# First layer's recurrence: a second pairwise add on GpSimd, a two-term add on VectorE, squares of the keys on ScalarE

### Which function is being tuned?

```python
k = k / (jnp.linalg.norm(k, axis=-1, keepdims=True) + 1e-06)
beta = jax.nn.sigmoid(x @ Wbeta + bbeta)[..., None]
def _step(Sm, inputs):
    q_t, k_t, v_t, beta_t = inputs
    Sk = jnp.einsum('bhde,bhe->bhd', Sm, k_t)
    delta = v_t - Sk
    Sm = Sm + beta_t[..., None] * jnp.einsum('bhd,bhe->bhde', delta, k_t)
    o_t = jnp.einsum('bhde,bhe->bhd', Sm, q_t)
    return (Sm, o_t)
```

### What does the change do?

The squares of the keys move from POOL to ACT, where they stand ahead of the evacuations of the tile after. `halve` gets a second addition, of four terms to two, on POOL. `outputs` on DVE adds the last two terms instead of reducing four. A new semaphore `summed` orders the two.

```diff
+            def squares(a):
+                act.wait_ge(turned, a + 1)
+                nc.scalar.activation(sqk[:].rearrange("p th d -> p (th d)"), tm[:, a % 2, 1], ACT.Square).then_inc(sqk_ready, 1)
...
             evacuate(0)
+            squares(0)
             root(0)
...
             for i in range(NT):
+                if i + 1 < NT:
+                    squares(i + 1)
                 if i + 2 < NT:
                     evacuate(i + 2)
...
-            def squares(a):
-                pool.wait_ge(turned, a + 1)
-                kk = tm[:, a % 2, 1].rearrange("p (th d) -> p th d", d=D0)
-                G.tensor_tensor(sqk[:], kk, kk, ALU.mult).then_inc(sqk_ready, 1)
-
-            def values(a):
-                if not a:
-                    pool.wait_ge(turned, 1)
+            def values(a):
+                pool.wait_ge(turned, a + 1)
...
                 G.tensor_tensor(both[:, :, 0:D0 // 2], both[:, :, 0:D0 // 2], both[:, :, D0 // 2:], ALU.add).then_inc(halved, 1)
+                pool.wait_ge(halved, i * 4 + j + 1)
+                G.tensor_tensor(both[:, :, 0:2], both[:, :, 0:2], both[:, :, 2:4], ALU.add).then_inc(summed, 1)
...
-            squares(0)
             values(0)
...
-                    if p == 0 and more:
-                        squares(i + 1)
...
             def outputs(i, j):
-                dve.wait_ge(halved, i * 4 + j + 1)
-                V.tensor_reduce(o_tm[:, j * P:(j + 1) * P], sq_q[:, 4 * j:4 * j + 4].rearrange("p t h e -> p (t h) e")[:, :, 0:D0 // 2],
-                                AX, ALU.add).then_inc(o_part, 1)
+                dve.wait_ge(summed, i * 4 + j + 1)
+                both = sq_q[:, 4 * j:4 * j + 4].rearrange("p t h e -> p (t h) e")
+                V.tensor_tensor(o_tm[:, j * P:(j + 1) * P], both[:, :, 0], both[:, :, 1], ALU.add).then_inc(o_part, 1)
```

More of the change, by code:

```diff
@@ L303, in delta_ffn @@
          stepped, state_ready, sq_ready, o_part, o_turned, o_projected, s_ready, h_ready, relu_ready, r2_ready, y_ready,
-         g_ready, mixed, lifted, gated, zeroed, cleared, halved, x_in0, x_in1) = ctx.enter_context(phase(
+         g_ready, mixed, lifted, gated, zeroed, cleared, halved, summed, x_in0, x_in1) = ctx.enter_context(phase(
              nc, "projected evacuated turned sqk_ready norm2 norm1 shifted rn_ready parts m_ready c_ready prepared s_gated "
              "stepped state_ready sq_ready o_part o_turned o_projected s_ready h_ready relu_ready r2_ready y_ready "
-             "g_ready mixed lifted gated zeroed cleared halved x_in0 x_in1"))
+             "g_ready mixed lifted gated zeroed cleared halved summed x_in0 x_in1"))
         x_ready = (x_in0, x_in1)
```

### Where does the old version spend its time?

The page is one execution under the profiler, slowest core; times in us unless marked ns, Lnnn a source line. Parts: engine busy times, 40 slices in busy tenths (PEclk is TensorE's granted clock), DMA queues, the critical chain, the costliest instruction groups (busy, mean ns, idle before and its releaser), DMA issues. The chain is left out here.

```text
span 5248.2 us, 46632 instructions
## 1 busy us (share of the span) xinstructions
PE 3853.0 (73%) x13222; PEld 1749.5 (33%) x13222; DVE 3624.2 (69%) x5283; ACT 2520.4 (48%) x3887; POOL 2940.0 (56%) x2250
## 2 busy tenths in 40 slices
PE   5444525894684998888787879898788777777776
PEld 2111202571231553333333345453333222232222
DVE  6999716212353676999999744454443499999999
ACT  4444411232252886666665334445246555555554
POOL 3888371106305446999999211113331389989897
PEclk7777768996786998999999988999899899989998
DMA  1110210111121113444444232331110233444442
GB/s 47 40 41 10 79 48 10 60 61 49 42 89 51 51 47 132 156 153 153 157 153 141 73 62 39 44 44 31 37 48 16 97 131 132 136 141 134 136 138 101
DMA packets 161699, 434.78 MB, mean 83 GB/s; under 512 B 28150, under 2 KB 51384, under 8 KB 160048
## 3 DMA queue, kind: packets, MB, share of 16 engines
q1 hardware_dynamic: 142512, 374.41, 23.5%
q0 software_dynamic: 18944, 57.57, 3.2%
HBM read 363.67 MB, written 68.68 MB: 82 GB/s over the span
## 5 line engine op out<-in xcount | busy, mean ns | idle before, releaser
L1648 ACT ACTIVATE mb_h<-m_dt,m_a_neg 128x512 f32<-128x512 f32 x1024 | 664.9, 681 | 722.8 <-DVE r L1801 332.8
L1512 PE MATMUL mb_y<-r,m_diag_y 128*128 128x512 f32 x1024 | 547.2, 669 | 272.2 <-POOL r L1728 162.5
L1792 DVE TENSOR_TENSOR_SCAN mb_h<-mb_h,m_u 128x1024 f32<-128x1024 f32 x320 | 734.0, 2294 | 10.8 <-DVE mb_h L1781 0.5
L1749 POOL TENSOR_TENSOR m_u<-m_bsb,m_dtx 128x1024 f32<-128x1024 f32 x256 | 596.0, 2357 | 21.1 <-DVE mb_h L1792 13.7
L1512 PE MATMUL mb_y<-m_hc,w_common 128*128 128x512 f32 x1024 | 494.2, 622 | 147.0 <-DVE m_hc L1801 87.5
L1749 POOL TENSOR_TENSOR m_u<-m_bsb,m_xs 128x1024 f32<-128x1024 f32 x256 | 599.1, 2364 | 0.0
L1792 DVE TENSOR_TENSOR_SCAN m_hs<-mb_h,m_u 128x1024 f32<-128x1024 f32 x192 | 437.5, 2279 | 0.2 <-POOL m_u L1749 0.2
L1512 PEld LDWEIGHTS mb_y<-r,m_diag_y 128*128 128x128 f32 x1024 | 196.3, 207 | 618.7 <-POOL r L1728 243.6
L2265 DVE TENSOR_REDUCE at_mx<-at_ps_s 128x4 f32<-128x512 f32 (+1 forms) x256 | 242.8, 957 | 219.4 <-PE at_ps_s L2079 219.2
L1728 POOL TENSOR_TENSOR r<-m_hs,m_csb 128x1024 f32<-128x1024 f32 x128 | 308.3, 2409 | 117.5 <-DVE m_hs L1792 117.1
L1512 PEld LDWEIGHTS mb_y<-m_hc,w_common 128*128 128x128 f32 x1024 | 190.1, 195 | 442.7 <-issue 191.7
(11 more groups left out here) (508 smaller groups left out, 8637.4 us busy)
## 6 DMA issues: line engine op xcount, KB each, us to landing
m_bsb<-bc_rows SPq DMA_DIRECT2D x256, 512.0 KB, 5.0
m_csb<-bc_rows SPq DMA_DIRECT2D x256, 512.0 KB, 4.0
at_q<-q_parts SPq DMA_DIRECT2D x144, 128.0 KB
x_slots<-d_zeros SPq DMA_DIRECT2D x8, 1024.0 KB, 5.1
kept_x<-r SPq DMA_DIRECT2D x2, 4096.0 KB
xg_xg<-x_slots SPq DMA_DIRECT2D x32, 256.0 KB
y_slots<-xg_yo POOLq DMA_DIRECT2D x32, 256.0 KB
xl_xg<-x_slots SPq DMA_DIRECT2D x32, 256.0 KB
```

Source lines behind the costliest of these rows:

```text
L1512: mm = nc.tensor.matmul(ps_y[:, h], weight, hc[:, q % RING, s], start=False, stop=g == GROUPS - 1 and s == SG - 1)
L1648: ins = nc.scalar.activation(ps_h[:, q % 2, s], dt[:, i % 2, h], ACT.Exp, scale=a_neg[:, n:n + 1])
L1749: nc.gpsimd.tensor_tensor(u[:, q % RING], bsb[:, n % RING], dtx[:, i % 2, h].unsqueeze(1).broadcast_to([P, SG, TILE]), ALU.mult).then_inc( ...
L1792: V.tensor_tensor_scan(flat(to), flat(ps_h[:, q % 2]), flat(u[:, q % RING]), 0.0, ALU.mult, ALU.add).then_inc(h_ready, 1)
```

### How fast was the old version?

| | us |
|---|---|
| median of 3 runs | 5261.08 (5255.7 to 5261.63) |
| profiled execution, its own time | 5249.89 |
| its span | 5248.2 |
| DVE busy in the span | 3624.2 (69%) |
| POOL busy in the span | 2940.0 (56%) |
| ACT busy in the span | 2520.4 (48%) |
| POOL: one product with queries, L493, x128, mean | 1.268 |
| POOL: one first add, L499, x64, mean | 1.267 |
| POOL: squares of the keys, L454, x16, mean | 1.040 |
| ACT: squares of 512 elements, L414, x64, mean | 0.630 |

### Did it help?

Slower: a run takes 0.61% more time than it did.

| | before | after |
|---|---|---|
| median, us | 5261.35 | 5295.02 |
| ratio, 95% interval | | 1.0061 [1.0048, 1.0074] |
| profiled execution, own time / span, us | 5249.89 / 5248.2 | 5289.83 / 5288.2 |
| third to last of the 16 transpositions (13 loops), us | 405.92 | 440.76 |
| one loop in the steady part, us | 31.20 | 33.96 |

The kernel is slower by 0.61%, some 33 us. One of its ten runs took 5506.71 us at a lower granted clock (0.772 instead of 0.88), and the ratio leaves it out. The profile puts the loss into the change's own place: 13 loops, one for each tile from one transposition (L543) to the next, grew by 34.8 us. The two profiled executions differ by 40.0 us in span; the 5.2 us outside these loops are less than the scatter of the runs of one kernel (5247.68 to 5273.85 us before).

A forecast was written before the change was run, and what follows sets the result against it. It took a serial loop of DVE's part and POOL's gapless stretch as the bound. Two adds at 0.77 us gave +1.5 us for each of 13 loops, about +20 us, less 1 us in the end tiles: 5280 us, range 5264 to 5292.

The forecast's parts named there:

- the root: Root of the norms, used by DVE's inverse: claimed to end 0.63 us later because the square on ACT goes first.
- the 0.4: The one shortened reduction in DVE's part: claimed to bring DVE 0.4 us earlier, lost again in waiting for the root.

### Why the prediction had the side right and the size wrong

The kernel became slower by 0.61%, 5261.35 to 5295.02 us, because the loop from one transposition of a tile (L543) to the next grew from 31.20 to 33.96 us. The forecast was 5280 us with a range to 5292. Half of the growth is the forecast cause: two of POOL's second adds stand in front of the product that releases the transposition, +1.37 us. The rest are waits between DVE and POOL, which the forecast did not have: +1.08 us on DVE and +0.40 on POOL.

The loop has two parts. "DVE's part" goes from the transposition to POOL's product with queries of the fourth step pair; "POOL's stretch" goes from there without a gap to the next transposition.

| part of the loop | growth, us | from |
|---|---|---|
| two second adds on POOL before its last product | +1.37 | POOL's stretch 17.31 before, 18.68 with the second adds alone |
| POOL's products beside DVE's additions of two SBUF tensors | +0.40 | stretch 19.08 with the squares put back, 18.68 with reductions in place of the additions as well |
| DVE's step of the inverse (L551) behind POOL's product | +1.08 | two loops of one trace, below |
| the root itself, late | +0.19 | rest of DVE's part, 14.89 - 13.62 - 1.08 |
| DVE's shorter sum of the last terms (`outputs`) in its part | -0.27 | 13.89 before, 13.62 with the squares put back |
| sum | +2.77 | measured 2.76 |

One run that enters none of these rows bears the sum out. With DVE reducing the last two terms instead of adding them, both waits were gone: the table then gives 31.20 + 1.37 + 0.19 - 0.27 = 32.49 us, and the loop was 32.48.

- The forecast said that the tile is a loop with two parts in series, and that DVE, though it looks like the bound, is not. Right. With the gate alone moved behind POOL's last product, POOL's work unchanged, the loop fell from 33.96 to 31.86 us and the transposition no longer waited for POOL. The forecast counted two products in POOL's stretch; there are five (in the trace of the kernel before at 282.48, 288.29, 289.51, 294.62 and 298.42). Its sum did not use the number, but three of the five are the ones that grew.
- It said that two of the four added POOL instructions lie in the gapless stretch, at 0.77 us each, +1.5 us. Right in kind and nearly in size: 2 x 0.61 us and the waits for its own results gave 1.37. With the second adds in the first and last groups alone, outside the stretch, the kernel took 1.0000 [0.9980, 1.0019] of the time before, and the loop was 30.93 us.
- It said that the squares that leave POOL lay outside the stretch, so that POOL gains nothing by their going. Right: with them alone on ACT the loop was 31.20 us as before.
- It said that the root comes 0.63 us later and DVE 0.4 earlier, so that DVE waits and the 0.4 is lost; DVE's part would stay as it was. This is the step that failed. The root came 0.52 us later (9.98 instead of 9.46 us behind the transposition), and the wait for it was 0.19 us against a gain of 0.27, so that much would have held. But DVE's part grew by 1.00 us, because DVE lost its place ahead of POOL. The end of the third step pair releases both DVE's step of the inverse and a product of POOL. Before, DVE started at 278.69 and POOL's product 0.16 us later:

```profile
278.85 1.27 POOL L493 TENSOR_TENSOR d_sq_q<-d_state,d_tm 128x512 f32<-128x512 f32 x1 [1.07 <-DVE d_state L597]
```

  After, DVE had to wait for the root and started 0.03 us behind the product, and its instruction of 0.2 us took 1.28. One trace holds both cases. The timeline of a loop of the kernel after in which DVE was first:

```profile
222.25 0.20 DVE L551 TENSOR_SCALAR d_nrm<-d_nrm 128x64 f32<-128x64 f32 x1
222.28 1.30 POOL L494 TENSOR_TENSOR d_sq_q<-d_state,d_tm 128x512 f32<-128x512 f32 x1
```

  and of the next one, in which POOL was:

```profile
255.09 1.26 POOL L494 TENSOR_TENSOR d_sq_q<-d_state,d_tm 128x512 f32<-128x512 f32 x1
255.13 1.28 DVE L551 TENSOR_SCALAR d_nrm<-d_nrm 128x64 f32<-128x64 f32 x1
```

  The first loop (transpositions at 212.24 and 245.12) lasted 32.88 us, the second (245.12 to 279.09) 33.97: 1.08 us for the instruction, 1.09 for the loop. POOL was first in 12 of the 13 loops. The squares on ACT alone did not do this, and the shorter `outputs` with the squares on POOL did not either (loops 31.20 and 32.70 with L551 at 0.2 us); only both together. The trace of the kernel before already had the case once, in a tile ahead of the 13 loops:

```profile
90.36 1.26 POOL L493 TENSOR_TENSOR d_sq_q<-d_state,d_tm 128x512 f32<-128x512 f32 x1
90.42 1.26 DVE L551 TENSOR_SCALAR d_nrm<-d_nrm 128x64 f32<-128x64 f32 x1 [0.32 <-ACT d_nrm L398]
```

- It said that four reductions of 0.676 us become additions of about 0.28 us, as L594. This failed too, as a price read from the wrong row. L594 has one input in PSUM; the new addition has both in SBUF. It took 0.38 us at best and 0.621 in the mean, as it waited for POOL's instructions, and where it came first POOL's products took 1.36 to 1.42 us instead of 1.27. On DVE this hardly mattered, since three of the four lie beside POOL's stretch, where DVE still had 2.03 us of idle time; but three of the products that grew lie there too, and that is the +0.40 us per loop. With a reduction of the two terms in its place DVE took 413 ns, and the products 1273 in the mean.
- Thirteen loops at +2.76 instead of +1.5 us are 36 instead of 20 us, and the measured span of those loops grew by 34.8, as one of them escaped the wait. With DVE reducing two terms, which took both waits away, the kernel took 1.0038 of the time before; that would be 5281 us, inside the forecast range.

The Trainium skill, page "SBUF — State Buffer", section "Who interferes with whom", says that a VectorE instruction with two SBUF inputs contends with a GpSimd instruction that reads SBUF, that `tensor_scalar` can enter a two-port mode and contend, that `tensor_reduce` never does on trn2, and: "Issue order, not op shape, decides who blocks." The trace agrees on all four: 0.38 to 1.43 us for the two-input addition, 0.20 or 1.28 us for the `tensor_scalar` by who started first, 675 to 686 ns for all 64 reductions of the kernel before. That it is a shared port and not another resource no run here separates; what the runs show is who waits for whom.

### What carries over to other kernels?

Work moved to an engine with idle time is free only where that idle time is: find the instruction that releases the other engine, and count what stands in front of it. When a step of DVE and one of POOL are released by the same event, see which starts first and by how much; a delay of 0.2 us that lets the other one in can cost its whole length. Take the price of a DVE instruction from a row with its inputs in the same memories, and prefer the form with one input beside a busy POOL.

### What did the runs show of the hardware?

A waiting instruction of DVE counts as busy: L551 at 289.09 lasted 1.28 us where it takes 0.2 alone, and the profile puts that time into its length and not into idle time before it. Such waits are found by comparing the mean of a line between two traces, or its smallest and largest length (184 and 1259 ns for L551 in the kernel before), not in the idle columns.

It also was not expected how sharp the order is. In the kernel after and in the one with the gate moved, L551 started 0.03 to 0.04 us behind POOL's product in 24 of the 26 loops and took 1.28 to 1.29 us each time; in the other two it started 0.03 us ahead and took 0.20. In the kernel in which DVE reduces two terms both started within 0.01 us of each other in 12 of 13 loops, and it took 0.20 us in all.
